# Split-operand (fp32r) products in the first stage of an adaLN block with a long convolution, and VectorE's work moved around them

**Profiler page.** One profiled execution on the slowest core, in us unless ns is written; L12 is line 12 of the kernel. 1 busy time (PEld: TensorE's weight loads), 2 busy tenths in 40 slices (PEclk: granted clock), 3 DMA queues, 4 the chain that ended last, 5 costly groups with the idle time before them and its releaser, 6 DMA issues.

```text
span 650.0 us, 11171 instructions
## 1 busy us (share of the span) xinstructions
PE 591.7 (91%) x3062; PEld 423.7 (65%) x3062; DVE 507.9 (78%) x1079; ACT 396.5 (61%) x913; POOL 231.7 (36%) x249
## 2 busy tenths in 40 slices
PE   1499999989255999999999999999999999999997
PEld 0244454447144777777877778777777877778775
DVE  4888888621325898988889898898988889898884
ACT  5378778751231675756656665575756657665565
POOL 1445545410220434414245241434414245241430
PEclk9999999999657999999999999999999999999999
DMA  7866777629612012031110202112031111202001
GB/s 182 251 197 224 233 222 218 231 70 304 227 46 74 0 42 66 24 89 48 41 58 30 67 30 80 48 40 65 24 89 48 41 55 34 67 29 82 16 0 32
DMA packets 57184, 60.54 MB, mean 93 GB/s; under 512 B 2560, under 2 KB 48464, under 8 KB 57040
## 3 DMA queue, kind: packets, MB, share of 16 engines
q1 hardware_dynamic: 52784, 54.05, 27.5%
q10 hardware_dynamic: 4384, 6.29, 2.8%
HBM read 47.47 MB, written 12.86 MB: 93 GB/s over the span
## 4 chain that ended last, share of the span: by engine, by line
PE 81%; DMA 6%; DVE 5%; ACT 3%; issue 3%; POOL 1%; SPq 0%; ACTq 0%; DVEq 0%; POOLq 0%
PE bank L993 32%; PE bank L1011 20%; PE bank L924 11%; PE bank L1063 6%; PE bank L914 6%; DMA convolved<-stage 3%; PE bank L1028 2%; PE bank L947 2%; DVE hid_lo L346 1%; PE bank L971 1%; DMA modulation<-xv 1%; DMA mod<-modulation 1%; DVE hid L732 1%; DMA toep_front<-wmod 1%; DVE res L670 0%
## 5 line engine op out<-in xcount | busy, mean ns | idle before, releaser
L346 DVE TENSOR_TENSOR hid_lo<-hid,hid_hi 128x512 fp32r<-128x512 f32 x176 | 150.3, 861 | 26.0 <-ACT hid_hi L527 23.8
L526 ACT ACTIVATE hid<-bank,w_sb 128x512 f32<-128x512 f32 x112 | 76.9, 686 | 77.4 <-PE bank L993 71.5
L924 PE MATMUL bank<-hT,win_taps 128*128 128x512 f32 (+2 forms) x192 | 88.5, 597 | 0.0
L993 PE MATMUL bank<-h2T_hi,w_hi 128*128 128x512 f32 x208 | 86.1, 414 | 1.6 <-DVE h2T_lo L735 1.5
L993 PE MATMUL bank<-h2T_lo,w_hi 128*128 128x512 f32 x208 | 82.6, 397 | 0.0
L993 PE MATMUL bank<-h2T_hi,w_lo 128*128 128x512 f32 x208 | 82.6, 397 | 0.0
L1011 PE MATMUL bank<-hid_hi,w_down_hi 128*128 128x512 f32 x192 | 80.3, 418 | 0.9 <-DVE hid_lo L346 0.3
L828 POOL TENSOR_SCALAR rstd<-mv 128x4 f32<-128x4 f32 x32 | 7.2, 225 | 202.4 <-DVE mv L684 202.4
L527 ACT ACTIVATE hid_hi<-bank,w_sb 128x512 fp32r<-128x512 f32 x112 | 76.4, 682 | 0.0
L1011 PE MATMUL bank<-hid_lo,w_down_hi 128*128 128x512 f32 x192 | 75.4, 393 | 0.0
L1011 PE MATMUL bank<-hid_hi,w_down_lo 128*128 128x512 f32 x192 | 75.0, 391 | 0.0
(11 more groups left out here) (117 smaller groups left out, 1176.5 us busy)
## 6 DMA issues: line engine op xcount, KB each, us to landing
toep_middle<-filter SPq DMA_DIRECT2D x8, 1024.0 KB, 6.7
toep_front<-filter SPq DMA_DIRECT2D x6, 1024.0 KB, 6.9
mod<-modulation SPq DMA_DIRECT2D x16, 384.0 KB, 3.5
mod<-modulation SPq DMA_DIRECT2D x16, 256.0 KB, 4.2
gate_rows<-stage ACTq DMA_DIRECT2D x16, 256.0 KB, 4.0
convolved<-stage SPq DMA_DIRECT2D x16, 256.0 KB, 5.4
xin<-x SPq DMA_DIRECT2D x16, 256.0 KB, 2.8
x_now<-gate_rows SPq DMA_DIRECT2D x16, 256.0 KB, 3.3
```

Source lines behind the costliest of these rows:

```text
L346: engine.tensor_tensor(ring(hid_lo, k), ring(hid, k), ring(hid_hi, k).bitcast(F32), ALU.subtract).then_inc(S["lo_pool" if k in LO_POOL els ...
L526: act.activation(ring(hid, k), UB[q % 4][:, :], ACT.Relu, bias=bias)
L924: i = pe.matmul(by_sequence(dst[:, :])[:, :, lag:], win_taps[:, at:at + P], by_sequence(h[:, :])[:, :, 0:length - lag], start=lag == 0, st ...
L993: i = pe.matmul(dst, w[:, column:column + width], x[:, :], start=first, stop=last)
```

**Timings so far.**

- time, median of 3 runs: 652.96 us (652.83 to 653.53)
- the profiled execution's own time: 651.84 us
- its span in the trace: 650.0 us
- TensorE busy: 591.7 us (91%)
- VectorE busy: 507.9 us (78%)
- ScalarE busy: 396.5 us (61%)
- GpSimd busy: 231.7 us (36%)
- two f32 matmul passes for each f32 product, first stage (lines 924 and 947): 0.59 us mean for each pass

**Task.**

```python
mod = silu(c) @ wmod                        # six rows for each sequence: sa, ca, ga, sb, cb, gb
h = layernorm(x) * (1 + ca) + sa
# first stage, for each sequence
z = rmsnorm(h, pre_norm_w) @ in_proj_w.T            # 128 -> 384 channels
z_pre = causal_depthwise_conv3(z, short_w) + short_b
x2, x1, v = split(z_pre, 3)                         # 128 channels each
# second stage: convolution of length 256 with a filter made from 16 poles
y = (conv(x1 * v, filter) + x1 * v * D_skip) * x2
# third stage
y = y @ out_proj_w.T + h
y = y + (gelu(zm @ l1_w.T) * (zm @ l2_w.T)) @ l3_w.T      # zm = rmsnorm(y)
x = x + ga * y
x = x + gb * routed_ffn(layernorm(x) * (1 + cb) + sb)
```

**Change tried.** The seven first-stage products of a step (three shifted for x2, one for x1, three shifted for v) are each made as three fp32r matmuls: high weights by high input, high weights by low input, low weights by high input. The weights are split once, by two more VectorE operations over 896 columns. The input's high word is what ScalarE's copy out of PSUM now writes as fp32r; its low word is a new VectorE subtraction in each step, between the statistics and the taps. The inputs have two zeroed columns ahead of each sequence, so that a shifted product covers all 512 columns. The buffers take more of SBUF, so the middle region holds seven Toeplitz matrices and the late region three.

```diff
-    FRONT, MIDDLE, LATE = 6, 8, 2
+    FRONT, MIDDLE, LATE = 6, 7, 3
...
-                win_x1 = sb0("win_x1", P)
-                win_taps = sb0("win_taps", 6 * P)
+                win_hi, win_lo = (sb0(f"win_{h}", 7 * P, F32R) for h in ("hi", "lo"))
...
-                hT = [sb0(f"hT{i}", GT) for i in range(2)]
+                hT_hi, hT_lo = ([sb0(f"hT{i}_{h}", SEQ * PADDED, F32R) for i in range(2)] for h in ("hi", "lo"))
...
+        def unpadded(t, lag=0):
+            return t[:, :].rearrange("p (b t) -> p b t", t=PADDED)[:, :, 2 - lag:2 - lag + length]
...
 # ScalarE, step
-                    act.activation(hT[odd][:, :], bank[0][:, :], ACT.Copy).then_inc(S["hT_s"], 1)
+                    act.activation(unpadded(hT_hi[odd]), by_sequence(bank[0][:, :]), ACT.Copy).then_inc(S["hT_s"], 1)
...
 # VectorE, scale_win
+                dve.wait_ge(S["win_full_s"], 1)
+                dve.tensor_copy(win_hi[:, :], win_full).then_inc(S["win_hi_s"], 1)
+                dve.wait_ge(S["win_hi_s"], 1)
+                dve.tensor_tensor(win_lo[:, :], win_full, win_hi[:, :].bitcast(F32), ALU.subtract).then_inc(S["win_scaled"], 1)
...
 # VectorE, step: behind statistics(s), ahead of the taps of group s-3
+                if has(s, 2, loop):
+                    dve.wait_ge(S["hT_s"], s - 1)
+                    dve.tensor_tensor(unpadded(hT_lo[odd]), by_sequence(bank[0][:, :]), unpadded(hT_hi[odd]).bitcast(F32), ALU.subtract).then_inc(S["hT_low"], 1)
...
 # TensorE
-            def with_taps(dst, h, first):
+            def with_taps(dst, odd, first):
                 for lag in range(3):
                     at = (first + 2 - lag) * P
-                    i = pe.matmul(by_sequence(dst[:, :])[:, :, lag:], win_taps[:, at:at + P],
-                                  by_sequence(h[:, :])[:, :, 0:length - lag], start=lag == 0, stop=lag == 2,
-                                  skip_group_check=True)
+                    for n, (w, h) in enumerate(((win_hi, hT_hi), (win_hi, hT_lo), (win_lo, hT_hi))):
+                        i = pe.matmul(by_sequence(dst[:, :]), w[:, at:at + P], unpadded(h[odd], lag),
+                                      start=lag == 0 and n == 0, stop=lag == 2 and n == 2)
...
                     if has(s, 3, loop):
                         pe.wait_ge(S["hT_s"], s - 2)
+                        pe.wait_ge(S["hT_low"], s - 2)
                     transposes(bank[0], hnorm).then_inc(S["trh"], 1)
...
-                    pe.matmul(z_bank(0, odd, 2)[:, :], win_x1[:, :], hT[odd][:, :], start=True, stop=True).then_inc(S["z_s"], 1)
+                    pe.wait_ge(S["hT_low"], s - 1)
+                    for n, (w, h) in enumerate(((win_hi, hT_hi), (win_hi, hT_lo), (win_lo, hT_hi))):
+                        i = pe.matmul(by_sequence(z_bank(0, odd, 2)[:, :]), w[:, 6 * P:], unpadded(h[odd]), start=n == 0, stop=n == 2)
+                    i.then_inc(S["z_s"], 1)
```

More of the change, by code:

```diff
@@ L63, in adaln_block @@
     SEQ = GT // length
+    PADDED = length + 2
     FFC = 3
@@ L180, in adaln_block @@
         win_sb = scratch[:, mod_at + (MOD + 11) * P:mod_at + (MOD + 14) * P]
+        win_full = scratch[:, mod_at + (MOD + 14) * P:mod_at + (MOD + 21) * P]
         wmod_sb = toep_front[:, wmod_at:]
         names = """down_in setup_in time_in wmod_in win_in raw_in w_in x_in0 x_in1 x_in2 rows_in mod_out filt_out silu mod_mm mod01_ready mod01_out mod_a mod_b mod_c mod_ready
-        half_set decay_done filt_acc filt_zero filt_sum filt_d win_scaled w_hi_s w_lo_s w_lo_pool gate_set
-        bn1 mvar1 veps1 rstd1_s cent_s h_s sumsq1_s meps1 rms1_s hnorm_s trh hT_s z_s zx2_s acc_s x2_s tap1 conv_s
+        half_set decay_done filt_acc filt_zero filt_sum filt_d win_full_s win_hi_s win_scaled w_hi_s w_lo_s w_lo_pool gate_set
+        bn1 mvar1 veps1 rstd1_s pad_zero cent_s h_s sumsq1_s meps1 rms1_s hnorm_s trh hT_s hT_low z_s zx2_s acc_s x2_s tap1 conv_s
         xvT_s trx xv_s
@@ L230, in group, with by_sequence @@
             return res[:, ds(s * GT, GT)]
+        def unpadded(t, lag=0):
+            return t[:, :].rearrange("p (b t) -> p b t", t=PADDED)[:, :, 2 - lag:2 - lag + length]
+        def by_sequence(ap):
+            return ap.rearrange("p (b t) -> p b t", t=length)
         def xv_group(s):
@@ L490, in setup_part @@
                     act.wait_ge(S["filt_d"], 1)
-                    act.wait_ge(S["win_scaled"], 2)
+                    act.wait_ge(S["win_scaled"], 1)
             act.sem_inc(S["xv_s"], 1)
@@ L637, in scale_win @@
                 dve.wait_ge(S["rows_in"], 32)
-                dve.tensor_scalar(win_x1[:, :], win_sb[:, P:2 * P], C("pre_w"), None, ALU.mult).then_inc(S["win_scaled"], 1)
+                dve.tensor_scalar(win_full[:, 6 * P:], win_sb[:, P:2 * P], C("pre_w"), None, ALU.mult)
                 for k in range(3):
@@ L641, in scale_win @@
                         at = (3 * n + k) * P
-                        i = dve.scalar_tensor_tensor(win_taps[:, at:at + P], win_sb[:, at_w:at_w + P], C("pre_w"), taps_row[:, at:at + P],
+                        i = dve.scalar_tensor_tensor(win_full[:, at:at + P], win_sb[:, at_w:at_w + P], C("pre_w"), taps_row[:, at:at + P],
                                                      ALU.mult, ALU.mult)
-                i.then_inc(S["win_scaled"], 1)
+                i.then_inc(S["win_full_s"], 1)
+                dve.wait_ge(S["win_full_s"], 1)
+                dve.tensor_copy(win_hi[:, :], win_full).then_inc(S["win_hi_s"], 1)
+                dve.wait_ge(S["win_hi_s"], 1)
+                dve.tensor_tensor(win_lo[:, :], win_full, win_hi[:, :].bitcast(F32), ALU.subtract).then_inc(S["win_scaled"], 1)
                 dve.wait_ge(S["gT_mm"], 1)
@@ L822, in _ @@
             pool.memset(filt_p, 0.0).then_inc(S["filt_zero"], 1)
+            for t in hT_hi + hT_lo:
+                i = pool.memset(t[:, :].rearrange("p (b t) -> p b t", t=PADDED)[:, :, 0:2].bitcast(F32), 0.0)
+            i.then_inc(S["pad_zero"], 1)
             pool.memset(half[:, :], -0.5).then_inc(S["half_set"], 1)
@@ L908, in _ @@
             i.then_inc(S["gT_mm"], 1)
-            pe.wait_ge(S["win_scaled"], 2)
+            pe.wait_ge(S["win_scaled"], 1)
+            pe.wait_ge(S["pad_zero"], 1)
             pe.wait_ge(S["gT_s"], 1)
@@ L915, in transposes @@
                 return i
-            def by_sequence(ap):
-                return ap.rearrange("p (b t) -> p b t", t=length)
-            def with_taps(dst, h, first):
+            def with_taps(dst, odd, first):
                 for lag in range(3):
                     at = (first + 2 - lag) * P
-                    i = pe.matmul(by_sequence(dst[:, :])[:, :, lag:], win_taps[:, at:at + P],
-                                  by_sequence(h[:, :])[:, :, 0:length - lag], start=lag == 0, stop=lag == 2,
-                                  skip_group_check=True)
+                    for n, (w, h) in enumerate(((win_hi, hT_hi), (win_hi, hT_lo), (win_lo, hT_hi))):
+                        i = pe.matmul(by_sequence(dst[:, :]), w[:, at:at + P], unpadded(h[odd], lag),
+                                      start=lag == 0 and n == 0, stop=lag == 2 and n == 2)
                 return i
@@ L941, in step @@
                         pe.wait_ge(S["x2_s"], s - 3)
-                    with_taps(bank[3], hT[1 - odd], 0).then_inc(S["zx2_s"], 1)
+                    with_taps(bank[3], 1 - odd, 0).then_inc(S["zx2_s"], 1)
                 if has(s, 2, loop):
@@ L946, in step @@
                         pe.wait_ge(S["conv_s"], s - 3)
-                    pe.matmul(z_bank(0, odd, 2)[:, :], win_x1[:, :], hT[odd][:, :], start=True, stop=True).then_inc(S["z_s"], 1)
+                    pe.wait_ge(S["hT_low"], s - 1)
+                    for n, (w, h) in enumerate(((win_hi, hT_hi), (win_hi, hT_lo), (win_lo, hT_hi))):
+                        i = pe.matmul(by_sequence(z_bank(0, odd, 2)[:, :]), w[:, 6 * P:], unpadded(h[odd]), start=n == 0, stop=n == 2)
+                    i.then_inc(S["z_s"], 1)
                     if has(s, 4, loop):
                         pe.wait_ge(S["acc_s"], (s - 3) * 2)
-                    with_taps(z_bank(1, odd, 2), hT[odd], 3).then_inc(S["z_s"], 1)
+                    with_taps(z_bank(1, odd, 2), odd, 3).then_inc(S["z_s"], 1)
             phase1(pe, step)
```

**After the run.** New time over old: 1.0088, so slower.

The changed kernel takes 658.23 us (median of four runs, 657.68 to 658.86) against 652.89 us for the kernel before (median of four runs; 652.96 was that of three): a ratio of 1.0088 (95% interval 1.0069 to 1.0108), 5.3 us slower. Its profiled execution took 658.86 us, with a span of 656.9 us. TensorE is now busy for 582.4 us (89%) and VectorE for 519.9 us (79%).

The account below looks back on a forecast made before the run. It took the loop to be paced by a ring of engines, not TensorE alone. Loop -1, drain -3.3, fill +3, weights' split +1.5 and second stage +3 gave +3.2, so 656.2 us, range 650.0 to 661.0.

Parts of the forecast that it names:

- The ring: First stage's loop: statistics, GpSimd's roots, scaling, transposes, copy, squares, acc, taps, normalising take about 13.8 us for two steps, keeping nearly all TensorE's saving.
- The loop's gain of 1 us: First stage's loop: TensorE saves 1.2 us a step, the ring keeps nearly all; 1 us allowed over 14 steps.
- the low word fits into VectorE's wait: First stage's loop: the low word costs VectorE some 0.7 us and fits into its 0.86 us wait before the taps.
- The fill: Steps ahead of the loop: late low word moves first products from 24.41 to about 31, delaying copy and squares: plus 3 us.
- The split of the weights: VectorE's chain at 13 to 17 us: splitting the weights adds 1.5 us.
- The drain: Steps behind the loop: the ring no longer closes, so TensorE's saving counts: minus 3.3 us.
- The second stage: Second stage, already waiting for its stores: another 1 MB loads there instead of under the loop, plus 3 us at 311 GB/s.

**Why the prediction was right, and where its terms were off.**

**The outcome and its main cause.** The kernel became slower by 5.3 us (658.23 against 652.89). The forecast was 656.2 us, with a range of 650 to 661, wide enough to hold a gain of 3 us as well. The main cause is the pipeline's fill, the unrolled steps ahead of the loop. There the low word of the first group stands on VectorE behind ten operations that sum the filter's poles, so that group's twelve products start at 33.0 us instead of 24.4 and run at half clock while the next group waits. With that one operation moved ahead of the pole sums the kernel took 655.39 us, 2.8 less. The second cause is the start of the second stage, where ScalarE issues three loads of 1 MB instead of two; with the third issued by the sync engine the kernel took 655.79 us, 2.4 less. By these times the two are about equal (each is known to about 1 us); by the trace the fill is the larger, 4.2 against 2.1 us. With both put right it took 653.34 us, a ratio of 1.0002 to the kernel before (0.9987 to 1.0017).

**The ring, right.** The prediction held that VectorE, GpSimd and ScalarE form a ring around a step that keeps TensorE's saving from the loop. TensorE was 100% busy there before, and its f32 passes were replaced by matmuls that take 1.2 us less a step. With all those short matmuls in place but no low word, a step took 6.97 us, as before the change. So TensorE's work filled a step that something else made just as long. That this is the ring has one direct sign: when TensorE's start behind ScalarE's scaling, a link of the ring, came 0.10 us earlier in every second step, those steps became 0.15 us shorter.

**The loop's gain of 1 us, wrong in sign.** In the changed kernel twelve steps took 0.54 us more, and a step took 7.04 us by the longer stretch. The prediction saw that the low word fits into VectorE's wait, and that was right. It missed that TensorE's transposes now begin from an idle engine. At the head of the loop it sees the scaling's end, goes through two more waits that were met long before, and only then starts, inside the ring: 0.24 us behind the scaling's end, against 0.14 with only one such wait. With the wait for the scaling put last it is 0.14 us too, and a step took 6.96 us. The kernel's time fell with it by 1.2 us by the medians (657.00), but the two intervals overlap, so this rests on the steps of the trace.

**The fill, right in mechanism, too small.** Forecast 3 us, measured 4.2 in the trace. The first products were forecast near 31 us and started at 33.0, since VectorE ran 2.2 us later by then, through a late input (0.8) and the split of the weights (1.3); the 4.2 are counted without that. The products started 0.43 us apart and not 0.23, since TensorE had stood idle for 7.1 us and its granted clock was 0.50 (1.2 GHz) until about 39 us; that is an estimated 2.4 us on twelve products. The kernel before ran its first products at the lower clock too, but nothing waited for them. Not all of the 4.2 us can be had back alone. With the first products sooner, the loop's first step grew to 8.2 us. By the trace a store's issue took 1.76 us there instead of 0.41 and held ScalarE, and TensorE's clock had fallen again; no run separates the two.

**The split of the weights, right.** Forecast 1.5 us; from the first statistics to the first normalisation the traces show 1.34 more. No run isolated it.

**The drain, right in mechanism, too large.** For the steps behind the loop the prediction forecast a gain of 3.3 us, without its working; 2.15 were found. It reckoned that TensorE's whole saving counts there. But TensorE waited for ScalarE's scaling (0.57 and 0.28 us in the last two steps with new input), so by the trace a part of the saving turned into waiting.

**The second stage, near in size by luck and wrong in cause.** Forecast 3 us for 1 MB more against the stores; the trace shows 2.1. The bytes were not it. With the same bytes and the third load issued by the sync engine the stage took 35.1 us, against 37.6 in the changed kernel and 35.5 before. What cost time was that ScalarE, which has the second stage's first copies to make, was held in its issues for 4.5 us. With only the regions changed in the kernel before, it became 1.6 us slower; but in that run's trace the second stage was not longer (35.2 us) and the issues took 2.4 us. Why three issues took 4.5 us in one kernel and 2.4 in another stays open. Open, too, is what lengthened that run's first two steps of the loop, to 7.8 and 8.6 us. That loss is in no term of the prediction, and in the changed kernel the late fill hides it.

**What to carry to other kernels.**

An engine that shows no idle time need not be the only one to set the pace: before shortening its work, follow the ring of the others around a step, and see what each of them waits for. When an operation is put "into the idle time of the loop", look at where the same code lands in the unrolled steps of the fill, behind what other work it queues there and who waits for it. A large DMA costs its issuing engine too, and waits that are met early belong ahead of the one that comes last.

**What the runs showed of the hardware.**

- The issue of a large load can hold its engine for long: three loads of 1 MB took ScalarE 4.51, 3.97, 4.01, 4.12 and 2.41 us in five kernels, two took 1.04 to 1.17 us. In the changed kernel the last of the three took 3.44 us by the chain of waits.
- The same small store can cost its issuer more at one time than at another: the issue of ScalarE's first 256 KB store took 0.41 us in the changed kernel, 0.80 in the kernel before and 1.51 to 1.76 in four others; the later ones took 0.34 to 0.38.
- Waits that are already met still cost something when they stand behind the one that comes last: with two of them there, the transposes at the loop's head began 0.24 us behind the scaling's end, with one or none 0.14; a step took 7.04, 6.97 and 6.96 us.
- A matmul of 512 columns in fp32r starts 0.23 us behind the one before at full clock and 0.43 at half clock (both in the fill after the change). A pass of an f32 product takes twice that: 0.43 us, and 0.86 in the fill before. An f32 product is two passes: 0.86 us at full clock, where three fp32r matmuls take 0.69.
- The granted clock on record can be wrong at the start of a trace: it reads 1.00 over 26 to 31 us in the kernel before and over 31 to 39 us with the wait for the scaling last, while f32 passes start 0.86 and fp32r matmuls 0.43 us apart.
